# Eight of the 57 expert tiles go from 256 to 128 slots

## What was changed

Each expert's count is now rounded up to 128 slots, and split into full tiles of 256 and at most one odd part of 128. The list has 49 full tiles and then eight tiles of 128, again the most that can be needed: 106 columns of 128 slots in place of 114. Gathers, transposes, copies, both products, Gelus, bias, gating and scatters of the last eight tiles handle one part. The weight loads stay one for each tile. The work on VectorE that gives each token its slot, and each tile its expert, has more operations.

```diff
 TS = 256
-TILES = TOK // TS + E
-SLOTS = TILES * TS
+FULL = TOK // TS
+TILES = FULL + E
+SLOTS = FULL * TS + E * P
...
+        def parts(k):
+            return 2 if k < FULL else 1
+        def column(k):
+            return 2 * k if k < FULL else FULL + k
...
             def gather(k):
-                for f in range(2):
-                    i = bass.IndirectOffsetOnAxis(ap=slot_id[:, 2 * k + f:2 * k + f + 1].bitcast(U32), axis=0)
+                for f in range(parts(k)):
+                    c = column(k) + f
+                    i = bass.IndirectOffsetOnAxis(ap=slot_id[:, c:c + 1].bitcast(U32), axis=0)
...
             def gelus(k):
                 for f in range(KF):
-                    act.activation(hid[k % 2][:, f, :], hidden_part(k, f), ACT.Gelu, bias=b1[:, f:f + 1]).then_inc(s_hid, 1)
+                    act.activation(hid[k % 2][:, f, 0:parts(k) * P], hidden_part(k, f), ACT.Gelu, bias=b1[:, f:f + 1]).then_inc(s_hid, 1)
...
             def tile_t(k):
-                for f in range(2):
+                for f in range(parts(k)):
...
             def hidden(k):
-                x = g_t[k % 2]
+                x = g_t[k % 2][:, :, 0:parts(k) * P]
...
             def expert_out(k):
-                for f in range(2):
+                for f in range(parts(k)):
...
-            link(dve.tensor_scalar(n_i, tot[:, :, COLS - 1], float(TS - 1), None, ALU.add))
+            link(dve.tensor_scalar(n_i, tot[:, :, COLS - 1], float(P - 1), None, ALU.add))
+            dve.tensor_scalar(odd_i, n_i, P.bit_length() - 1, None, ALU.logical_shift_right).then_inc(s_d, 1)
+            steps[0] += 1
             link(dve.tensor_scalar(n_i, n_i, TS.bit_length() - 1, None, ALU.logical_shift_right))
...
-            link(dve.tensor_tensor(base_e, tile_end, tiles_e, ALU.subtract))
-            link(dve.tensor_scalar(base_e, base_e, float(TS), None, ALU.mult))
-            link(dve.tensor_tensor(place, oh, base_e.unsqueeze(2).to_broadcast([H0, E, COLS]), ALU.mult))
-            link(dve.tensor_reduce(destf, place.rearrange("p e c -> p c e"), AX.X, ALU.add))
-            link(dve.tensor_tensor(destf, destf, rank_t, ALU.add))
...
+            link(dve.tensor_tensor(place, oh, packed.unsqueeze(2).to_broadcast([H0, E, COLS]), ALU.mult))
+            link(dve.tensor_reduce(spot, place.rearrange("p e c -> p c e"), AX.X, ALU.add))
+            link(dve.tensor_copy(spot_i, spot))
+            link(dve.tensor_scalar(part_i, spot_i, 63, None, ALU.bitwise_and))
...
+            link(dve.tensor_scalar(spot_i, spot_i, 6, None, ALU.logical_shift_right))
...
+            link(dve.scalar_tensor_tensor(out=spot, in0=spot, scalar=float(P), in1=limit, op0=ALU.mult, op1=ALU.subtract))
+            link(dve.tensor_tensor(spot, spot, behind, ALU.mult))
+            link(dve.tensor_tensor(destf, destf, spot, ALU.add))
             dve.tensor_tensor(destf, destf, absent, ALU.subtract).then_inc(s_dest, 1)
...
-            link(dve.tensor_tensor(tile_cmp, tile_no.unsqueeze(2).to_broadcast([P, TILES, E]),
-                                   end_p.unsqueeze(1).to_broadcast([P, TILES, E]), ALU.is_ge))
-            link(dve.tensor_reduce(tile_of, tile_cmp, AX.X, ALU.add))
-            link(dve.tensor_scalar(tile_of, tile_of, float(E - 1), None, ALU.min))
+            link(dve.tensor_tensor(tile_cmp.rearrange("p t a e -> p t (a e)"), tile_no.unsqueeze(2).to_broadcast([P, TILES, 2 * E]),
+                                   end_p.rearrange("p a e -> p (a e)").unsqueeze(1).to_broadcast([P, TILES, 2 * E]), ALU.is_ge))
+
+            def owner(out, v, scratch):
+                link(dve.tensor_scalar(scratch, v[0], float(E), -float(E), ALU.is_ge, ALU.mult))
+                link(dve.tensor_tensor(out, v[0], v[1], ALU.add))
+                link(dve.tensor_tensor(out, out, scratch, ALU.add))
+                link(dve.tensor_scalar(out, out, float(E - 1), None, ALU.min))
+
+            link(dve.tensor_reduce(tile_sum, tile_cmp, AX.X, ALU.add))
+            owner(tile_of, (tile_sum[:, :, 0], tile_sum[:, :, 1]), tile_cmp[:, :, 0, 0])
...
             def finish(k):
-                for f in range(2):
-                    c = 2 * k + f
+                for f in range(parts(k)):
+                    c = column(k) + f
```

More of the change, by code:

```diff
@@ L206, in build @@
         first = carve(H0, P)
-        tiles_e, tile_end, base_e = (carve(H0, E) for _ in range(3))
-        n_i = carve(H0, E).bitcast(I32)
+        full_e, odd_e, full_end, odd_end, packed = (carve(H0, E) for _ in range(5))
+        ends = carve(H0, 2, E)
+        tail = carve(H0, 1)
+        n_i, odd_i = (carve(H0, E).bitcast(I32) for _ in range(2))
+        spot, limit, behind, full_at = (carve(H0, COLS) for _ in range(4))
+        spot_i, part_i = (carve(H0, COLS).bitcast(I32) for _ in range(2))
         tile_no = carve(P, TILES)
-        tile_cmp = carve(P, TILES, E)
+        tile_cmp = carve(P, TILES, 2, E)
+        tile_sum = carve(P, TILES, 2)
         tile_of = carve(P, TILES)
         tile_ex = carve(1, TILES).bitcast(I32)
-        end_p = carve(P, E)
-        cmp_p = carve(P, E)
+        end_p = carve(P, 2, E)
+        cmp_p = carve(P, 2, E)
+        sum_p = carve(P, 2)
         column_p = carve(P, 1)
@@ L405, in kept_copy @@
             return [v % NG for v in KEPT].index(u % NG)
+        def parts(k):
+            return 2 if k < FULL else 1
+        def column(k):
+            return 2 * k if k < FULL else FULL + k
         def hidden_part(g, f):
             r = g % 2
+            n = parts(g) * P
             if f < 4:
-                return ps_hid[r][f % 2][:, f // 2 * TS:(f // 2 + 1) * TS]
-            return ps_last[:, (f - 4) * TS:(f - 3) * TS]
+                return ps_hid[r][f % 2][:, f // 2 * TS:f // 2 * TS + n]
+            return ps_last[:, (f - 4) * TS:(f - 4) * TS + n]
         block = ctx.enter_context(nc.Block())
@@ L498, in _ @@
             for r in range(RING):
-                sp.wait_ge(s_put[r], 32 * ((TILES + RING - 1 - r) // RING))
+                sp.wait_ge(s_put[r], 16 * sum(parts(k) for k in range(r, TILES, RING)))
         @block.gpsimd
@@ L577, in slot_consts @@
                 pool.iota(iota, [[1, P]], base=0, channel_multiplier=0, allow_small_or_imprecise_dtypes=True).then_inc(s_pool1, 1)
-                pool.iota(tile_no, [[1, TILES]], base=0, channel_multiplier=0,
+                pool.iota(tile_no[:, 0:FULL], [[2, FULL]], base=0, channel_multiplier=0,
+                          allow_small_or_imprecise_dtypes=True)
+                pool.iota(tile_no[:, FULL:TILES], [[1, E]], base=2 * FULL, channel_multiplier=0,
                           allow_small_or_imprecise_dtypes=True).then_inc(s_pool1, 1)
@@ L1018, in tile_copies @@
                 need(act, s_m1, k - 1)
-                act.activation(g_t[r][:, 0, :], ps_t[:, 0:TS], ACT.Copy)
-                act.activation(g_t[r][0:DLO, 1, :], ps_t[0:DLO, TS:2 * TS], ACT.Copy)
-                act.activation(g_t[r][DLO:P, 1, :], ps_t[0:DLO, TS:2 * TS], ACT.Copy).then_inc(s_mtc, 1)
+                n = parts(k) * P
+                act.activation(g_t[r][:, 0, 0:n], ps_t[:, 0:n], ACT.Copy)
+                act.activation(g_t[r][0:DLO, 1, 0:n], ps_t[0:DLO, TS:TS + n], ACT.Copy)
+                act.activation(g_t[r][DLO:P, 1, 0:n], ps_t[0:DLO, TS:TS + n], ACT.Copy).then_inc(s_mtc, 1)
             def gelus(k):
@@ L1376, in _ @@
             pe.wait_ge(s_ends, 1)
-            pe.matmul(ps_s[:, 0:E], first, tile_end, start=True, stop=True).then_inc(s_endp, 1)
+            pe.matmul(ps_s[:, 0:2 * E], first, ends.rearrange("p a e -> p (a e)"), start=True, stop=True).then_inc(s_endp, 1)
             pe.wait_ge(s_dest, 1)
@@ L1411, in tile_t @@
                 g = k % RING
-                pe.wait_ge(s_gat[g], 32 * (k // RING + 1))
+                pe.wait_ge(s_gat[g], 32 * (k // RING) + 16 * parts(k))
                 need(pe, s_mtc, k)
-                for f in range(2):
+                for f in range(parts(k)):
                     pe.transpose(ps_t[:, f * P:(f + 1) * P], grow[g][:, f, DIM:DIM + P], ident[:, :])
@@ L1716, in _ @@
             ranks(LAST, 2)
-            link(dve.tensor_scalar(n_i, tot[:, :, COLS - 1], float(TS - 1), None, ALU.add))
+            link(dve.tensor_scalar(n_i, tot[:, :, COLS - 1], float(P - 1), None, ALU.add))
+            dve.tensor_scalar(odd_i, n_i, P.bit_length() - 1, None, ALU.logical_shift_right).then_inc(s_d, 1)
+            steps[0] += 1
             link(dve.tensor_scalar(n_i, n_i, TS.bit_length() - 1, None, ALU.logical_shift_right))
-            link(dve.tensor_copy(tiles_e, n_i))
-            dve.tensor_tensor_scan(tile_end, one_cols[:, 0:E], tiles_e, 0.0, ALU.mult, ALU.add).then_inc(s_ends, 1)
@@ L1721, in _ @@
-            dve.wait_ge(s_ends, 1)
-            link(dve.tensor_tensor(base_e, tile_end, tiles_e, ALU.subtract))
-            link(dve.tensor_scalar(base_e, base_e, float(TS), None, ALU.mult))
-            link(dve.tensor_tensor(place, oh, base_e.unsqueeze(2).to_broadcast([H0, E, COLS]), ALU.mult))
```

(71 more changed lines are left out.)

## The program it belongs to

```python
def _L0_ffn_ref(x, switch_w, switch_b, w1, b1, w2, b2):
    B, S, D = x.shape                      # 64, 197, 192
    E = w1.shape[0]                        # 8
    xf = x.reshape(-1, D)
    N = xf.shape[0]
    capacity = int(1.25 * N / E)
    probs = jax.nn.softmax(xf @ switch_w + switch_b, axis=-1)
    prob_max = jnp.max(probs, axis=-1)
    routes = jnp.argmax(probs, axis=-1)
    ...
    keep = rank < capacity
    ...
    h = jax.nn.gelu(jnp.einsum('ecd,edf->ecf', buf[:E], w1) + b1[:, None, :], approximate=False)  # 768 wide
    o = jnp.einsum('ecf,efd->ecd', h, w2) + b2[:, None, :]
    y_exp = o[routes, dest_c]
    y = jnp.where(keep[:, None], y_exp, xf)
    out = y * prob_max[:, None]
    return out.reshape(B, S, D)
h = h + _L0_ffn_ref(_layernorm(h, axis=-1), ...)
```

## The kernel as it stood

| | |
|---|---|
| median of 3 runs (lowest to highest) | 2715.95 us (2714.69 to 2716.16) |
| profiled execution: its time / its span | 2714.78 us / 2713.1 us |
| busy share of the span: TensorE, VectorE, ScalarE, GpSimd | 88%, 82%, 76%, 80% |
| L1450, second product of a tile, 1,368 matmuls | 232.5 us busy |
| L1429, first product on 128 rows, 684 matmuls | 158.8 us busy |
| L1437, first product on 64 rows, 684 matmuls | 89.3 us busy |
| L1028, Gelu on 128x256, 342 of them | 131.2 us busy, mean 483 ns |
| weights of one tile's expert, 57 loads | 1155 KB, median 5.3 us from issue to landing |

### One profiled run, no edit

The page is one execution under the profiler, slowest core; times in us unless marked ns, Lnnn a source line. Parts: engine busy times, 40 slices in busy tenths (PEclk is TensorE's granted clock), DMA queues, the critical chain, the costliest instruction groups (busy, mean ns, idle before and its releaser), DMA issues. The chain is left out here.

```text
span 2713.1 us, 37989 instructions
## 1 busy us (share of the span) xinstructions
PE 2391.5 (88%) x12595; PEld 1520.8 (56%) x12595; DVE 2231.1 (82%) x2290; ACT 2066.3 (76%) x4606; POOL 2178.8 (80%) x1019
## 2 busy tenths in 40 slices
PE   7788898888998888999889998898875689999997
PEld 4444555445555545555445555455531578888886
DVE  1799999999999999999999999999999863222222
ACT  2789988999999999898998999999975543333332
POOL 0599999999999999999999999999998135444432
PEclk9999999999999999999999999999986699999999
DMA  3455555555544555554555544555541236666652
GB/s 109 122 120 132 133 125 117 129 137 132 120 117 117 125 134 133 124 133 117 126 138 132 121 117 117 125 131 134 129 112 36 90 110 222 209 212 210 209 177 90
DMA packets 165466, 361.09 MB, mean 133 GB/s; under 512 B 18353, under 2 KB 89593, under 8 KB 157848
## 3 DMA queue, kind: packets, MB, share of 16 engines
q1 hardware_dynamic: 152504, 329.59, 48.1%
q0 software_dynamic: 12768, 29.08, 3.3%
HBM read 293.86 MB, written 69.30 MB: 134 GB/s over the span
## 5 line engine op out<-in xcount | busy, mean ns | idle before, releaser
L1579 DVE TENSOR_TENSOR_SCAN arena<-banks,arena 128x788 f32<-128x788 f32 x768 | 1340.6, 1779 | 1.4 <-ACT banks L713 1.0
L525 POOL TENSOR_TENSOR arena<-arena 128x1576 f32<-128x1576 f32 x384 | 1242.8, 3261 | 22.1 <-DVE arena L1579 21.2
L713 ACT ACTIVATE banks<-arena,neg_a 128x392 f32<-128x392 f32 x1536 | 838.9, 580 | 91.9 <-DVE arena L1579 84.8
L1568 DVE TENSOR_TENSOR arena<-arena,banks 128x1576 f32<-128x1576 f32 x320 | 566.1, 1769 | 23.3 <-PE banks L1109 12.3
L1125 PE MATMUL banks<-arena,gather_q 128*32 128x394 f32 x3072 | 341.2, 525 | 22.7 <-POOL arena L525 21.7
L1786 DVE TENSOR_TENSOR arena<-banks,arena 128x384 f32<-128x384 f32 x57 | 31.8, 558 | 347.4 <-PE banks L1450 347.4
L673 POOL DMA_INDIRECT out_tokens<-arena x114 | 115.3, 1011 | 243.4 <-DVE arena L1801 223.3
L1072 PE MATMUL banks<-arena,v_lo 128*128 128x394 f32 x768 | 292.7, 525 | 8.9 <-ACT arena L796 8.1
L1051 PE MATMUL banks<-wtok,arena 128*99 128x192 f32 x1536 | 264.9, 330 | 14.0 <-DMA arena<-in_x 11.6
L1051 PEld LDWEIGHTS banks<-wtok,arena 128*99 128x99 f32 x1536 | 249.7, 167 | 36.1 <-issue 30.4
L1019 ACT ACTIVATE arena<-banks 128x256 f32<-128x256 f32 x57 | 22.0, 385 | 295.5 <-PE banks L1416 295.5
(11 more groups left out here) (245 smaller groups left out, 4129.3 us busy)
## 6 DMA issues: line engine op xcount, KB each, us to landing
arena<-delta_du_scratch SPq DMA_DIRECT2D x384, 394.0 KB, 10.5
arena<-in_w_pack SPq DMA_DIRECT2D x57, 1155.0 KB, 5.3
delta_du_scratch<-arena SPq DMA_DIRECT2D x96, 394.0 KB, 3.3
arena<-in_x SPq DMA_DIRECT2D x32, 1176.0 KB, 10.5
rows_scratch<-arena SPq DMA_DIRECT2D x32, 297.0 KB
rows_scratch<-arena SPq DMA_DIRECT2D x32, 294.0 KB
arena<-in_b SPq DMA_DIRECT2D x57, 96.0 KB, 5.3
arena<-in_conv_w SPq DMA_DIRECT2D x1, 2304.0 KB, 11.0
```

The costliest lines, as they stand in the source:

```text
L525: pool.tensor_tensor(v[:, :, :], v[:, :, :], c_rep[(NG * n + u % NG) % CREPS].unsqueeze(1).to_broadcast([P, NQ, N2]), ALU.mult).then_inc(s ...
L713: ins = act.activation(o, d, ACT.Exp, scale=neg_a[:, c:c + 1])
L1568: dve.tensor_tensor(hb[(UNITS * n + u) % BUFS][:, :, :], rep[m][:, :, 1, :], ps_b[:, 0:N2].unsqueeze(1).to_broadcast([P, NQ, N2]), ALU.mul ...
L1579: dve.tensor_tensor_scan(v, decay[k % 2], v, 0.0, ALU.mult, ALU.add).then_inc(s_scan, 1)
```

## Expected

It took TensorE to bound the stage after the image pairs, where the change acts. Its terms, -34.3 + 3 - 1.5 + 5.6 + 2.6 - 1.8 = -26.4 us, gave 2689.5 us, between 2683 and 2697.

## Timing with the edit

Faster: a run takes 0.98% less time than it did.

| | before | after |
|---|---|---|
| median, lowest to highest | 2715.32 us (2714.57 to 2716.16, 4 runs) | 2687.8 us (2685.47 to 2690.1, 4 runs) |
| profiled execution: its time / its span | 2714.78 / 2713.1 us | 2688.49 / 2686.8 us |

The ratio is 0.9902, 95% interval 0.9889 to 0.9914: 27.5 us less, about 1% and clear of the noise. 2689.5 us was forecast.

What follows compares the result with a forecast made beforehand.

Steps and rivals of the forecast that it cites:

- Half a tile for half the slots: Last eight tiles, TensorE: half of 8.58 us saved on each, 34.3 us, less 3 us for 64-row matmuls and Gelu waits.
- The pace that the forecast read from two transposes: TensorE: transposes of 128 columns start 0.11 us apart, the wide matmuls' pace, so weight loads mostly still hide.
- waits on the Gelus: Last eight tiles: Gelus have less time to hide; part of the 3 us estimated together with the 64-row matmuls.
- Weight loads as the pace of a 128-slot tile: Rival: 1.2 MB weight loads or the Gelu chain keep eight tiles at about 8.58 us, 2721 us; given little chance.
- The chain on VectorE: Between the last pair and the one-hot products: longer, with nothing else running; 5.6 us more, and 2.6 us for owners.
- the slots: VectorE after the last pair: nine more operations on 99x8 and fourteen on 99x128, 5.6 us more.
- the owners: VectorE: owner comparison and its reduction double, seven small operations join; 2.6 us more.
- The narrower one-hots: VectorE: 106 columns in place of 114, three 0.86 us operations lose 7% in eleven groups; 1.8 us back.
- The end: Tail of the kernel: the last tile's two additions, gating and scatter are halved; 1.5 us less, an estimate.

## Review

### Why the forecast held, and which of its terms did not

**The main cause is TensorE's work in the last eight expert tiles.** With everything else of the change kept, but those tiles 256 slots wide again on TensorE and ScalarE, the kernel took 2717.93 us, against 2686.74 us for the changed kernel and 2715.96 us for the kernel before on the same chip: 31.2 us hang on that width, and the rest of the change comes to +2.0 us, within the noise of the medians (their ratio is 1.0006, 0.9996 to 1.0015). In that run's chain of waits the tiles were 8.57 us apart with TensorE working throughout; in the changed kernel a 128-slot tile takes 4.62 us where nothing waits.

**Half a tile for half the slots: nearly.** The forecast took 4.29 us a tile and 3 us over all eight for what does not halve. TensorE's own part of that is 8 x (4.62 - 4.29) = 2.6 us: the twelve 64-row matmuls take 0.96 us against 1.50 at full width, the twelve 128-row ones 1.34 to 1.43 against 2.59. The pace that the forecast read from two transposes, 0.11 us for 128 columns, thus held for the 128-row matmuls (1.34 us for twelve), and most of the rest lies in the 64-row ones. The Trainium skill, "TensorE: Matmul & The Clock Gate", section "LDWEIGHTS (loading the stationary operand)", says that a weight load's time follows its columns, not its rows. The trace before agrees, with mean loads of 185 ns on 64 rows and 191 ns on 128. Short matmuls have less time to cover such a load, and loads were under way in 4.76 of 5.00 us among the 128-slot tiles, in 8.97 of 10.00 among full ones; no run took the loads away, so this stays a likely reason, not a shown one. The forecast also named waits on the Gelus: none appeared in the first profile, where TensorE worked without a gap from 2639.71 to 2655.70 us.

**Weight loads as the pace of a 128-slot tile: the danger was real, the size small.** The forecast gave little to eight tiles held at 8.58 us by loads or Gelus, and they were not. But there are waits on loads, which the sum put at nothing because the loads run three tiles ahead: 4.4 us in the first profile, 1.2 in a second one of the same kernel. Three tiles ahead is an order and not a time: a load has 15.7 us to land among full tiles and 7.5 us among the 128-slot ones. A tile's loads are 1155 + 96 KB of 1,024 bytes, 1.28 MB, and 1.28 MB in 4.62 us are 277 GB/s; the DMA engines moved 282 to 344 GB/s at a share of 0.83 to 0.99 in that stretch, with other transfers among it, so little slack is left. In the first profile the output bias, loaded behind the weights, landed 9.58 us after its issue. TensorE idled for 2.64 us, and the next group ran at a granted clock of 0.50, the lower of its two levels, 1.2 GHz (2.93 us in place of 1.34). With a semaphore of its own for the bias the time did not move (2686.83 us against 2686.74) and the weights themselves landed up to 8.4 us after their issue, so the bias alone is not the cause. Which load will be late, and why, stays open. The Trainium skill, "DMA: Bandwidth & Descriptors", section "Why a DMA increments its semaphore by 16 and not by 1", says that a DMA runs on up to 16 engines that finish independently; no run here shows the engines of one load apart. Whether fewer bytes would end the waits was not tried.

**The chain on VectorE: right place, and a cost that it leaves behind.** Forecast were +5.6 us for the slots and +2.6 us for the owners; measured were +4.47 and +2.25 (operations on 99x128 took 0.22 to 0.29 us, and those that need not wait for the one before start 0.13 to 0.20 us after it). The narrower one-hots gave back about what was said: two groups come every 7.26 us in place of 7.65, about 2.1 us in eleven groups against 1.8 (three operations of 0.86 us, 7% and eleven groups make 2.0, so the forecast's 1.8 was a small slip).

**The step that failed: the sum took VectorE's chain alone and left out TensorE's clock.** While VectorE computes the owners, TensorE now idles for 3.4 us (0.5 us before), its granted clock falls, and the next group of one-hot products takes 6.5 us at 0.52 of the clock, near the lower of its two levels, 1.2 GHz, instead of 3.5 us: VectorE then waits 3.0 us. With 14 unused matrix products in that gap the clock stayed at 1.00, the group took 3.5 us, and the kernel took 2683.49 us, 3.25 less. The intervals of the two medians overlap, but the traces agree: from the first operation on the counts to the end, less the waits for loads, that execution took 543.1 us, and three without the products 546.4 each. The Trainium skill, "TensorE: Matmul & The Clock Gate", section "What's actually happening", puts it so: "the default state is throttled, and activity releases the throttle." That agrees with this run. So the stretch of one-hots and owners cost 3.03 us where the forecast's terms (2.6 - 1.8) made 0.8.

**The end: mis-sized.** Forecast was 1.5 us less for the last tile's additions and scatter. Measured are 6.89 us less from the start of the last second product, of which 1.95 us are half of that product and belong to the eight halves: 4.9 us. At the end the additions of two tiles and four scatters, 1.29 us apart, stand in a row; halving takes 3.45 us out of it (from the last bias addition to the end of the last scatter 3.76 us against 7.21), and 1.5 us come after the last scatter (6.4 against 7.9).

So the time came out near the forecast partly by luck: errors cancelled. In this profile the eight tiles and the end together give 25.37 + 6.89 = 32.3 us, against 34.3 - 3 + 1.5 = 32.8: the waits for loads, 4.4 us, and the end, 3.4 us better than said, nearly meet. VectorE's part was 7.5 us (4.47 + 3.03) against 6.4. The last 1.5 us are in parts that the change does not touch: the pairs ended 1.03 us earlier in this execution, a point that moves by up to 2.7 us between executions, and the stretch up to tile 47 was 0.5 us shorter.

### What to carry to other kernels

Where one engine works without a gap, as TensorE did here, halving the size of some tiles can give nearly half of their time, but price what does not halve beside it: here the weights of a tile, whose transfer was hidden behind 8.6 us and hardly fits into 4.6. A load that is a fixed number of tiles ahead has less time to land when the tiles get shorter. A few microseconds more on one engine can cost twice: look at what the engine that waits for it does next, and at which clock. At the end of this kernel short operations stand one behind another, and most of what was taken off the last tiles counted.

### What was not expected of the hardware

- An idle stretch of 3.4 us on TensorE was followed by a group at a clock of 0.52 that took 6.5 us in place of 3.5; 14 products that nobody reads saved 3.3 us.
- In two executions a load of 96 KB landed 9.6 us after its issue, at a DMA share of 0.9, where the median among full tiles is 5.2 us; in a third it was a load of weights, 8.4 us after its own.
- The end of the 32 pairs moved by 2.7 us between executions of kernels with the same work up to there (the first operation on the counts at 2135.98 us in one, 2138.71 in another). A difference of 2 us between two medians of four runs therefore says little, and the trace of the stretch more.
